# Row sums of short stages: diagonals and a matmul in place of a DMA transpose

**Profiler page.** How to read it: one execution, slowest core, us unless ns; L and a number is a source line. 1 busy time by engine, 2 the same in 40 slices (tenths; PEclk the granted TensorE clock), 3 DMA queues, 4 the chain that set the end, 5 groups by cost and what they waited for, 6 DMA issues and landing times.

```text
span 1768.1 us, 31969 instructions; the slowest of 8 cores (1747.3 to 1768.1 us)
## 1 busy us (share of the span) xinstructions
PE 1352.4 (76%) x9088; PEld 646.0 (37%) x9088; DVE 1033.0 (58%) x1481; ACT 809.9 (46%) x1536; POOL 870.2 (49%) x1027
## 2 busy tenths in 40 slices
PE   3546789889877777768779989998877787777755
PEld 1213244434343333333334434443334343333322
DVE  4333246546664667766867335655655566787662
ACT  0113324454445545556742433464434654567741
POOL 8114648394723735435632395647651554632322
PEclk8868789999999999988989989998999999989987
DMA  9999879999999999999998859998999999999996
GB/s 162 159 176 164 157 147 235 226 212 190 237 205 216 184 189 203 255 187 214 192 187 204 197 137 184 255 210 197 206 219 210 203 200 189 228 224 213 205 166 131
DMA packets 707080, 348.19 MB, mean 197 GB/s; under 512 B 627024, under 2 KB 663904, under 8 KB 706912
## 3 DMA queue, kind: packets, MB, share of 16 engines
q1 hardware_dynamic: 665984, 297.90, 84.4%
q0 software_dynamic: 40928, 48.25, 18.7%
HBM read 182.46 MB, written 31.46 MB: 121 GB/s over the span
## 4 chain that ended last, share of the span: by engine, by line
SPq 32%; PE 27%; DMA 17%; issue 9%; DVE 7%; ACT 4%; POOL 3%; DVEq 0%; ACTq 0%; POOLq 0%
SPq L434 21%; PE ps L754 16%; DMA pt<-pbuf 9%; SPq L444 4%; SPq L416 3%; PE ps L787 3%; DMA swp<-swp 3%; DMA rr<-rb 3%; PE ps L811 3%; SPq L398 2%; PE ps L752 2%; DVE nm L911 2%; DMA wtmp<-wall 2%; PE ps L740 2%; SPq L421 1%
## 5 line engine op out<-in xcount | busy, mean ns | idle before, releaser
L1001 ACT ACTIVATE pbuf<-ps,nm 128x128 bf16<-128x128 f32 (+11 forms) x384 | 366.7, 955 | 658.3 <-DVE nm L911 518.6
L911 DVE TENSOR_REDUCE nm<-ps 128x1 f32<-128x128 f32 (+11 forms) x384 | 390.0, 1019 | 362.7 <-PE ps L792 297.0
L787 PE MATMUL ps<-ktil,qdup 64*128 64x512 bf16 (+3 forms) x1280 | 250.9, 363 | 144.7 <-ACT pbuf L1006 83.1
L581 POOL CAST rb<-rec 128x256 bf16<-128x256 f32 x160 | 63.2, 407 | 447.2 <-DVE rec L935 297.2
L754 PE MATMUL ps<-xr,wbuf 128*128 128x512 bf16 x1024 | 259.6, 399 | 27.4 <-ACT rt L1024 12.9
L754 PE MATMUL ps<-xn,wbuf 128*128 128x512 bf16 x768 | 217.0, 429 | 82.5 <-DVE ktil L877 37.3
L811 PE MATMUL ps<-pt,vtok 128*64 128x256 bf16 (+1 forms) x2304 | 178.3, 284 | 69.4 <-DMA pt<-pbuf 32.6
L1006 ACT ACTIVATE pbuf<-ps,nm 128x640 bf16<-128x640 f32 (+3 forms) x128 | 122.3, 955 | 168.7 <-DMA pt<-pbuf 98.9
L787 PEld LDWEIGHTS ps<-ktil,qdup 64*128 64x128 bf16 x1280 | 67.1, 94 | 351.1 <-issue 349.1
L922 DVE TENSOR_SCALAR_CACHE_REDUCE ps<-ps,nm 128x1024 f32<-128x1024 f32 x128 | 165.4, 1292 | 46.9 <-PE ps L787 33.2
L917 DVE TENSOR_REDUCE nm<-ps 128x1 f32<-128x640 f32 (+3 forms) x128 | 129.8, 1014 | 48.6 <-PE ps L787 25.1
(11 more groups left out here) (71 smaller groups left out, 1814.8 us busy)
## 6 DMA issues: line engine op xcount, KB each, us to landing
wbuf<-wtmp SPq DMA_DIRECT2D x220, 512.0 KB, 4.7
swp<-swp SPq DMA_DIRECT2D x128, 128.0 KB, 3.7
y<-rt POOLq DMA_DIRECT2D x32, 512.0 KB, 5.9
wtmp<-wall POOLq DMA_DIRECT2D x24, 512.0 KB, 30.0
xn<-x POOLq DMA_DIRECT2D x32, 256.0 KB, 8.8
pt<-pbuf SPq DMA_TRANSPOSE x512, 4.9
rt<-x POOLq DMA_DIRECT2D x32, 256.0 KB, 8.0
qdup<-qdup SPq DMA_DIRECT2D x48, 128.0 KB, 5.1
```

The lines of the kernel that those rows point to most:

```text
L787: mm = e.matmul(ps[:, co:co + N], qd4[r:r + 64, h // 2, chn % 2, 128 * t:128 * t + 128], kt4[r:r + 64, h // 2, chn, 0:N], start=True, stop ...
L911: e.tensor_reduce(out=nm[:, i:i + 1], in_=ps[:, c0:c0 + kext], axis=AX.X, op=OP.max, negate=True).then_inc(v_max, 1)
L1001: e.activation(P[:, 0:kext], ps[:, c0:c0 + kext], AF.Exp, bias=nm[:, i:i + 1], scale=1.0, accum_out=l0[:, i:i + 1]).then_inc(a_exp, 1)
```

**Starting point.**

| | us |
|---|---|
| time before, median of 3 | 1771.23 |
| the profiled execution, its own time | 1769.64 |
| its span on the slowest core (the cores: 1747.3 to 1768.1) | 1768.1 |
| TensorE matmul busy, 9088 instructions | 1352.4 |
| VectorE busy | 1033.0 |
| ScalarE busy | 809.9 |
| GpSimd busy | 870.2 |

**Computes.**

```python
xn = layernorm(x)                        # x: 16 x 2048 x 1024, no gain or bias
K, Q, V = split(xn @ W_kqv.T)            # 16 heads of 64; rope on Q and K
p = softmax(causal(Q @ K.T / 8))
attn = (p @ V) @ W_o.T
xp = xn moved by one token, zero ahead of the first
xr = mu_r * xn + (1 - mu_r) * xp         # xk likewise with mu_k
ffn = sigmoid(xr @ W_r.T) * (square(relu(xk @ W_k.T)) @ W_v.T)
y = x + attn + ffn
```

**Patch.** In positions 0 to 2 (96 of the 128 sets) GpSimd no longer copies the reciprocals for a transpose. With `affine_select` it writes four 128 x 128 diagonal matrices into `rr`, 512 elements wide. Ahead of the first half of the set's product with V, TensorE multiplies a matrix of ones with them, in two matmuls of 256 columns, into the free half of bank 6. ScalarE copies that half into `rb`, as bf16, once the product is done, and VectorE reads it from there. The emptying comes one step later than before, except for the last set of a block, and stands ahead of VectorE's dense evacuations that have the same step. The product with V now also waits for the diagonals. Position 3 keeps its transpose.

```diff
--- before.py
+++ after.py
@@ -178,6 +178,11 @@
     return 16 * (b // NJ) + s
 
 
+def short_ord(S):
+
+    return 48 * (S // 64) + S % 64
+
+
 
 FIRST = (((0,), (1,), (2,), (3,)), ((0, 1), (2, 3)), ((0, 1, 2), (3, 4, 5)), ((0, 1), (4, 5), (2, 3)))
 SECOND = ((), (), (), ((2, 3), (0, 1), (4, 5)))
@@ -253,8 +258,10 @@
 
 PV_AT = [[(S, g - pv_start(S // 16, S % 16)) for S in range(16 * NBLK)
           if 0 <= g - pv_start(S // 16, S % 16) < DUR] for g in range(END)]
-EV_AT = [[S for S in range(16 * NBLK) if pv_start(S // 16, S % 16) + DUR + (1 if S // 16 % NJ == 3 and S % 16 < 15 else 0) == g]
+EV_AT = [[S for S in range(16 * NBLK) if pv_start(S // 16, S % 16) + DUR + (0 if S % 16 == 15 else 1) == g]
          for g in range(END)]
+COPY_AT = [[S for S in range(16 * NBLK) if S // 16 % NJ < 3 and pv_start(S // 16, S % 16) + DUR == g]
+           for g in range(END)]
 REC_AT = [[S for S in range(16 * NBLK) if rec_step(S // 16, S % 16) == g] for g in range(END)]
 
 
@@ -362,6 +369,7 @@
     p_d, p_qk, p_pv = (sem("p_" + n) for n in ("d", "qk", "pv"))
     v_init, v_d, v_max, v_rec, v_ev, v_mix, v_msq = (
         sem("v_" + n) for n in ("init", "d", "max", "rec", "ev", "mix", "msq"))
+    a_rr = sem("a_rr")
     a_d, a_exp, a_rstd, a_ek = (sem("a_" + n) for n in ("d", "exp", "rstd", "ek"))
     g_init, g_rb, g_rope, g_col, g_lsq, s_cen, s_scl, g_dif, g_ka, g_dm, g_ls, g_r1, g_at, g_mu = (
         sem(n) for n in ("g_init", "g_rb", "g_rope", "g_col", "g_lsq", "s_cen", "s_scl", "g_dif", "g_ka",
@@ -435,13 +443,12 @@
                                   in_=p_slot(b, u)[:, 0:kext]).then_inc(d_p[U % NPB], 16)
 
         def turn_rec(S):
-            n = 512 if S // 16 % NJ == 3 else 256
             e.wait_ge(g_rb, S + 1)
             if S >= 2:
                 e.wait_ge(v_ev, S - 1)
                 if (S - 2) // 16 % NJ == 3:
                     e.wait_ge(g_at, split_ord((S - 2) // 16, (S - 2) % 16) + 1)
-            e.dma_start_transpose(out=rr[S % 2][:][:, 0:n].rearrange("p (t q) -> p t q", q=128), in_=rb[:][:, 0:n]
+            e.dma_start_transpose(out=rr[S % 2][:].rearrange("p (t q) -> p t q", q=128), in_=rb[:]
                                   ).then_inc(d_r[S % 2], 16)
 
         maps(0)
@@ -456,7 +463,8 @@
             if g < 64 * NBLK:
                 turn(b, st)
             for S in SPREAD_AT[g - 1] if g > 0 else []:
-                turn_rec(S)
+                if S // 16 % NJ == 3:
+                    turn_rec(S)
             for i in range(NSLOT, len(LOADS)):
                 if STEP[LAST_OF[i - NSLOT]] == g:
                     load(i)
@@ -568,16 +576,28 @@
             e.wait_ge(g_ls, 2 * k + 1)
             e.tensor_tensor(out=l0[:, c:c + 4], in0=l0[:, c:c + 4], in1=l1[:, c:c + 4], op=OP.add).then_inc(g_ls, 1)
 
+        def diagonals(S):
+
+            e.wait_ge(v_rec, S + 1)
+            if S >= 2:
+                e.wait_ge(v_ev, S - 1)
+                if (S - 2) // 16 % NJ == 3:
+                    e.wait_ge(g_at, split_ord((S - 2) // 16, (S - 2) % 16) + 1)
+            e.affine_select(out=rr[S % 2][:].rearrange("p (m q) -> p m q", m=4),
+                            in_=rec[S % 2][:, 0:4].unsqueeze(2).broadcast_to([128, 4, 128]), pattern=[[0, 4], [-1, 128]],
+                            compare_op=OP.is_equal, fill=0.0, base=0, channel_multiplier=1).then_inc(g_rb, 1)
+
         def spread(S):
-            k = 2 if S // 16 % NJ == 3 else 1
+            k = split_ord(S // 16, S % 16)
             e.wait_ge(v_rec, S + 1)
-            if k == 2:
-                e.tensor_tensor(out=rec[S % 2][:, 4:8], in0=rec[S % 2][:, 0:4], in1=ek[S % 2][:], op=OP.mult
-                                ).then_inc(g_r1, 1)
-                e.wait_ge(g_r1, split_ord(S // 16, S % 16) + 1)
-            if S >= 1:
-                e.wait_ge(d_r[(S - 1) % 2], 16 * ((S - 1) // 2 + 1))
-            for w in range(k):
+            e.tensor_tensor(out=rec[S % 2][:, 4:8], in0=rec[S % 2][:, 0:4], in1=ek[S % 2][:], op=OP.mult
+                            ).then_inc(g_r1, 1)
+            e.wait_ge(g_r1, k + 1)
+            if S % 16 == 0:
+                e.wait_ge(v_ev, S)
+            if k >= 1:
+                e.wait_ge(d_r[(k - 1) % 2], 16 * ((k - 1) // 2 + 1))
+            for w in range(2):
                 op = e.tensor_copy(rb[:][:, 256 * w:256 * w + 256].rearrange("p (t j d) -> p t j d", t=2, j=2),
                                    rec[S % 2][:, 4 * w:4 * w + 4].rearrange("p (j t) -> p t j", j=2)
                                    .unsqueeze(3).broadcast_to([128, 2, 2, 64]))
@@ -637,7 +657,10 @@
                 if S // 16 % NJ == 3:
                     row_sum(S)
             for S in SPREAD_AT[g]:
-                spread(S)
+                if S // 16 % NJ == 3:
+                    spread(S)
+                else:
+                    diagonals(S)
             for bb in (b, b + 1):
                 for c in range(4):
                     if bb < NBLK and 4 * bb + c > 0 and after("Q", bb, 2 * c + 1, 5 if c else 4) == g:
@@ -804,6 +827,11 @@
                     e.wait_ge(a_d, A_D[NUM[("V", b, 2 * (s // 4) + 1)]])
                 for U in range(4 * S, 4 * S + 4):
                     e.wait_ge(d_p[U % NPB], p_val(U))
+            if J < 3 and part == 0:
+                e.wait_ge(g_rb, S + 1)
+                for j in range(2):
+                    e.matmul(ps[64 * j:64 * j + 64, 3328:3584], ones[:, 0:64], rr[S % 2][:][:, 256 * j:256 * j + 256],
+                             start=True, stop=True)
             for kti in range(nk * part // DUR, nk * (part + 1) // DUR):
                 qs = 128 * max(0, kti - 4 * J - t0)
                 o = 512 * 6 + (256 if J == 3 and kti >= 8 else 0)
@@ -938,14 +966,15 @@
             b, s = S // 16, S % 16
             pair, q0 = s // 2, 256 * (s % 2)
             e.wait_ge(p_pv, 2 * S + 2)
-            e.wait_ge(d_r[S % 2], 16 * (S // 2 + 1))
             if b % NJ == 3:
+                e.wait_ge(d_r[S % 2], 16 * (split_ord(b, s) // 2 + 1))
                 e.tensor_tensor(out=rr[S % 2][:], in0=ps[:, 3072:3584], in1=rr[S % 2][:], op=OP.mult).then_inc(v_ev, 1)
             else:
+                e.wait_ge(a_rr, short_ord(S) + 1)
                 if b > 0 and s == 2:
                     e.wait_ge(p_d, NUM[("O", b - 1, 7)] + 1)
                 e.tensor_tensor(out=at3[:, att_slot(b, pair), q0:q0 + 256], in0=ps[:, 3072:3072 + 256],
-                                in1=rr[S % 2][:, 0:256], op=OP.mult).then_inc(v_ev, 1)
+                                in1=rb[:][:, 256 * (S % 2):256 * (S % 2) + 256], op=OP.mult).then_inc(v_ev, 1)
 
         dense(0)
         dense(1)
@@ -966,10 +995,14 @@
 
             if g < 64 * NBLK:
                 row_max(b, st, lambda: evacs(True) if BETWEEN else None)
+            for S in EV_AT[g]:
+                if S // 16 % NJ < 3:
+                    evac(S)
             if g >= 64 * NBLK or not BETWEEN:
                 evacs(True)
             for S in EV_AT[g]:
-                evac(S)
+                if S // 16 % NJ == 3:
+                    evac(S)
             evacs(False)
             for S in SPREAD_AT[g]:
                 recip(S)
@@ -1031,6 +1064,16 @@
                 e.activation(vt3[:, t:t + 2, 256 * c:256 * c + 256], src.rearrange("p (t d) -> p t d", t=2), AF.Copy
                              ).then_inc(a_d, 1)
 
+        def rr_copy(S):
+
+            e.wait_ge(p_pv, 2 * S + 2)
+            if S >= 2:
+                e.wait_ge(v_ev, S - 1)
+            if S % 64 == 0 and S > 0:
+                k = split_ord((S - 1) // 16, 15)
+                e.wait_ge(d_r[k % 2], 16 * (k // 2 + 1))
+            e.activation(rb[:][:, 256 * (S % 2):256 * (S % 2) + 256], ps[:, 3328:3584], AF.Copy).then_inc(a_rr, 1)
+
         def ln_rstd(b):
             e.wait_ge(v_d, V_D[NUM[("T", b, 0)]])
             e.activation(rstd, rstd, AF.Ln, bias=1e-5, scale=1.0).then_inc(a_rstd, 1)
@@ -1046,6 +1089,8 @@
             b, st = g // 64, g % 64
             if g < 64 * NBLK:
                 soft(b, st)
+            for S in COPY_AT[g]:
+                rr_copy(S)
             for S in REC_AT[g]:
                 if S // 16 % NJ == 3:
                     factor(S)
```

**Estimate beforehand.** The prediction took SyncE's queue as the bound, with TensorE close behind. From 1771 us it took 52 for the relief and added 13 for matmuls and 5 for waits: 1737 us, range 1700 to 1778.

**After the run.** Run time went up by 0.82%.

The changed kernel takes 1788.44 us (median of 6 runs), the kernel before 1773.3 us in the runs beside them: a ratio of 1.0082 with a 95% interval of 1.0054 to 1.011. It is 0.8% slower. The profiled execution has a span of 1788.2 us on its slowest core, core 0; before, it was 1768.1 us on core 3.

The account below looks back on a forecast made before the run.

Parts of the forecast that it names:

- What bounds the kernel: SyncE's queue bounds the kernel more than any engine: its issues hold 32% of the chain of waits, TensorE 27%.
- The relief, 52 us: SyncE's queue without 96 of 128 map transposes: about 52 us back of 93 us on the chain, TensorE being close behind.
- TensorE's added matmuls, 13 us, and nothing for ScalarE and GpSimd: Two matmuls a set add 13 us on TensorE; ScalarE's at most 57 us and GpSimd's 39 us fall in idle time.
- The later emptying and the wait for the diagonals, together 5 us: Bank 6's later emptying and the diagonals cost TensorE some 5 us, mostly at ends of blocks where sets stand closer.
- The wait for the diagonals alone: TensorE's wait for the diagonals, given no size of its own within the 5 us shared with the later emptying.
- The strongest way to the other side: Late emptying holds the next set's product: 58 us plus 13 us outweigh 52 us, about 1790 us; slower by over 0.5%: 0.15.

**Why the prediction was wrong.**

The prediction was 1737 us, faster; the kernel became 0.8% slower, 1788.44 us. The main cause is the emptying of PSUM bank 6, which the change moved one step later, in places into the very step in which TensorE needs the bank again. With that move alone, on the kernel before, the time rose by 2.1% (1815.04 us, interval 1.2% to 3.1%). With the rest of the change kept, the emptying put back to its old step and ScalarE's copy moved ahead of the exponentials for it, the time fell from 1788.44 to 1746.48 us.

- **What bounds the kernel: no run speaks against it.** The prediction took SyncE's queue as the bound, ahead of any engine. With the map work of positions 0 to 2 left out (the queue's transposes and GpSimd's copies) and nothing in its place, the kernel took 1725.13 us, 2.6% less, and the queue's share of the chain fell from 32% to 24%.
- **The relief, 52 us: right in size.** It was a little more than half of the 93 us that those transposes held on the chain. The run without any map work there measures 47 us, between 34 and 59.
- **TensorE's added matmuls, 13 us, and nothing for ScalarE and GpSimd: about right.** The kernel with the emptying on time and all added work took about 20 us more than the one without any map work (ratios 0.9847 and 0.9737, whose intervals overlap a little). The two matmuls of a set are on the timeline for 0.30 us as a pair, and the product's first matmul starts 0.11 us after the pair starts (262.50 and 262.61 us on core 0), about 11 us over 96 sets. The copy took 373 ns, the diagonals 634 ns. How the 20 us divide was not measured.
- **The later emptying and the wait for the diagonals, together 5 us: this step failed.** Putting the emptying back, with the copy moved ahead, gave 42 us. The same move on the kernel before cost 38 us, between 20 and 55; 23 us of mean span on cores 4 to 7, where the granted clock was nearly the same (0.907 and 0.912). TensorE waited for the emptying 36.1 us per core in 15 waits of 2.4 us each, where it had waited 6.8 us in 3. The prediction named the ends of blocks, where sets stand closer, but gave no working for its 5 us. In positions 0 and 1 the products of sets 14 and 15 start three steps after the one before, and the emptying now stands in that third step, behind the row maximum of scores that TensorE computes just ahead of the product. In one such wait of 3.43 us on the timeline, TensorE waits for the rest of two dense evacuations (0.9 us), the row maximum (1.4 us more), the emptying (0.41 us), and 0.68 us until the matmul starts. Putting back just those 8 of 96 emptyings gave 26 us of the 42, for 1760.8 us.
- **The wait for the diagonals alone: small in the changed kernel.** There it is 2.2 us per core, in one wait. With the emptying on time it is 7.8 us, more than the 5 us that the prediction gave to both waits, and part of the 20 us above.
- **The strongest way to the other side named the cause, and its time came out by luck.** It gave 0.6 us on each of 96 sets, 58 us, and 1790 us; the time was 1788.44. The waits are 15 per core, of 0.75 to 3.6 us on core 0, and 20.3 of their 36.1 us are at 8 known sets. A chance of 0.15 was too low for something whose worst places could be counted in the code.

From the measured differences, 1774 - 47 for the relief + 20 for the added work on time + 42 for the late emptying = 1789 us. That closes by construction, as every term is a difference between two of the same runs. A check that need not close is this: the ratio of the late emptying alone times that of the changed kernel with all on time is 1.0213 x 0.9847 = 1.0057, and 1.0082 was measured. The two agree within the first ratio's interval, but part of that ratio goes with the lower clock of its runs (0.884 against 0.913 on cores 0 to 3). As the mean of the 8 cores in the profiled executions, the late emptying alone loses 22.0 us by the last step, while in the changed kernel the late emptying and copy lose 50.1 us (22.2 against -27.9).

So the move costs more in the changed kernel than on the kernel before. Two things on record point the same way, without a run that isolates them. On the kernel before, the later step also hid the landing of the map's DMA: VectorE's waits for it fell from 56.4 to 17.2 us per core. And in the changed kernel ScalarE's copy, behind the exponentials, makes the output product wait 5.7 us in 4 waits per core even where the emptying was not moved; with all copies ahead of the exponentials these waits are gone. What the step and the copy's place cost apart stays open. So does the remainder at the 8 sets: they brought 26 us back while the waits for the emptying fell by 18.4 us (36.1 to 17.7).

**What to carry to other kernels.**

When a change moves an instruction that frees a buffer, count for every stage, its ends above all, in how many steps the buffer is wanted again, and look at what stands ahead of that instruction in its engine's order. If it lands in the same step as its consumer, behind work that the consumer's engine has only just fed, the consumer waits at least for that work; here, at the eight closest sets, such waits were 2.1 to 3.6 us each on one core. A replacement that needs one more hop (here a copy out of PSUM) need not come later: the copy stood behind the exponentials of its step, and with the copy ahead of them the emptying could stay where it was, for 1746.48 us instead of 1788.44. An even price per set hides such places: here 8 of 96 sets held 26 of 42 us.

**What the runs showed of the hardware.**

A transpose of 128 x 256 that holds SyncE's queue for 1.198 us was replaced by two matmuls of 256 columns (0.30 us for both), a PSUM copy of 0.373 us on ScalarE and 0.634 us of diagonals on GpSimd. Together these durations are 1.3 us, without the waits between them; the DMA's transpose took 3.6 us from issue to landing (median). The Trainium skill, in VectorE: DVE Perf Modes, section The three transpose paths, gives 390 ns for a 128 x 128 transpose on TensorE and 1309 ns by DMA; the order of the two agrees here, where the map is twice as wide and the matmuls multiply ones with diagonals.

I had not expected that GpSimd's select, which writes 512 elements a partition, takes 634 ns where its copy of 256 took 407 ns: about 1.6 times, not twice. Nor had I expected that leaving out the map work is worth 2.6% of the time, although VectorE's and ScalarE's busy times hardly move (1033.0 to 1037.2 us and 809.9 to 809.3 us) and GpSimd, 35.5 us less busy, was half idle before.
